# Attention outputs stored raw to DRAM instead of transposed on TensorE, and maxima tiles spread unevenly over a quad

## What was changed

`turn`, `o_keep` and the tile `attn` go. `oT` becomes two buffers, each of which SyncE stores raw (128 x 512) to a DRAM scratch. When a head is stored, GpSimd adds the four partition groups in DRAM with three accumulating DMAs, one after another (`sum_groups`). The sums are loaded to SBUF already transposed (`num`), the denominators as rows, which VectorE inverts, SyncE stores and loads again, broadcast over the 16 rows of a head (`rden`). In the output stage the projection reads `num` times `rden` directly as the stationary operand; transposes and copies there go too. The last head's upper half passes through DRAM while the attention stage still runs, its lower half at the head of the output stage. Apart from this, the maxima tiles of a quad, so far a quarter ahead of each score block, are laid ahead of the four blocks as two quarters, one, one, none.

```diff
-                oT = sb("oT", [P, CH], scope=scope)
+                oT = [sb(f"oT{q}", [P, CH], scope=scope) for q in range(2)]
...
+                TILE_SHARE = (0, 2, 3, 4, 4)
...
+                    def store(h, u):
+                        qt = QUADS[u][0]
+                        wait_apart(sp, "sp", o_copied, START + NCH * h + NCH - qt)
+                        sp.dma_start(o_dram[bass.ds(h, 1), :, qt * CH:(qt + 1) * CH].rearrange("h p s -> (h p) s"),
+                                     oT[qt % 2][:]).then_inc(o_stored[qt % 2], 16)
...
+                            if ends_tile(u):
+                                store(h, u)
+                            if qt % 2 == 0 and b == qt and not last:
+                                wait_apart(sp, "sp", pv_done, START + NQ * h + u + 1 + CREDIT)
+                                load(h + 2, j, slice(qt * CH, (qt + 2) * CH), loaded[j])
...
+                        if last and h == H - 1:
+                            sum_groups(pool, o_stored, o_summed, h, 2, slice(S // 2, S))
+                        else:
+                            sum_groups(pool, o_stored, o_summed, h, 4, slice(0, S))
...
-                        act.wait_ge(o_turned, START + q)
-                        act.copy(oT[:], psO[:]).then_inc(o_copied, 1)
-                    def o_keep(h, u):
-                        act.wait_ge(o_turned, START + NCH * h + NCH - qt)
-                        act.copy(attn[:, 4 * qt:4 * qt + 4, bass.ds(h, 1), :].rearrange("p b h d -> p b (h d)"),
-                                 psO[:, 0:P].rearrange("p (b d) -> p b d", b=4)[:, :, 0:VW]).then_inc(o_kept, 1)
+                        act.wait_ge(o_stored[qt % 2], START + 16 * (NCH // 2 * h + (NCH - 1 - qt) // 2))
+                        act.copy(oT[qt % 2][:], psO[:]).then_inc(o_copied, 1)
...
-                            pe.wait_ge(o_kept, START + NCH * h + NCH - 1 - qt)
+                            pe.wait_ge(o_copied, START + NCH * h + NCH - 1 - qt)
...
-                    def turn(h, u):
-                        pe.wait_ge(o_copied, START + NCH * h + NCH - QUADS[u][0])
-                        for b in range(4):
-                            ins = pe.matmul(psO[:, 32 * b:32 * b + 32], oT[:, b * P:(b + 1) * P], con("fold"), start=True, stop=True)
-                        ins.then_inc(o_turned, 1)
...
-                                for t, of_next in tiles[n * len(tiles) // 4:(n + 1) * len(tiles) // 4]:
+                                for t, of_next in tiles[TILE_SHARE[n] * len(tiles) // 4:TILE_SHARE[n + 1] * len(tiles) // 4]:
...
-                                if n == 1 and before_last and ends_tile(before_last[2]):
-                                    turn(before_last[0], before_last[2])
...
+        def sum_groups(pool, o_stored, o_summed, h, tiles, cols):
+            for q in range(2):
+                wait_apart(pool, "pool", o_stored[q], START + 16 * (NCH // 2 * h + tiles))
+            for g in (1, 2, 3):
+                pool.dma_start(o_dram[bass.ds(h, 1), 0:32, cols].rearrange("h p s -> (h p) s"),
+                               o_dram[bass.ds(h, 1), 32 * g:32 * g + 32, cols].rearrange("h p s -> (h p) s"),
+                               accum_op=ALU.add, max_dma_last_dim=8192).then_inc(o_summed, 16)
+                wait_apart(pool, "pool", o_summed, SUMS * h + (SUMS if cols.stop < S else 0) + 16 * g)
...
+        def load_num(eng, num, first, end, cols, arrived):
+            for half, lo, hi, rows in head_rows(first, end):
+                eng.dma_start(num[rows, half, cols], o_dram[lo:hi, 0:HD, cols]).then_inc(arrived, 16)
+        def load_rden(eng, rden, first, end, cols, arrived):
+            for half, lo, hi, rows in head_rows(first, end):
+                eng.dma_start(rden[rows, half, cols],
+                             rden_dram[lo:hi, cols].unsqueeze(1).to_broadcast([hi - lo, HD, cols.stop - cols.start])).then_inc(arrived, 16)
...
+                    sum_groups(pool, o_stored, o_summed, H - 1, 4, slice(0, S // 2))
...
+                    wait_apart(act, "act", o_summed, SUMS * (H + 1))
+                    last_den(act, den_last, 1, den_loaded)
+                    load_num(act, num, H - 1, H, slice(0, S // 2), rest_loaded)
+                    act.wait_ge(den_turned, START + 1)
+                    last_rden(act, den_last, 1, rden_stored)
+                    act.wait_ge(rden_stored, START + 16)
+                    load_rden(act, rden, H - 1, H, slice(0, S // 2), rest_loaded)
...
+                        dve.tensor_tensor(num[:, :, cols], num[:, :, cols], rden[:, :, cols], ALU.mult).then_inc(normed, 1)
...
+                        for b in range(2):
+                            at = (4 * c + 2 * p + b) * P
+                            for k in range(KD):
+                                ins = pe.matmul(psP[:, n % 4, b * D:(b + 1) * D], num[:, k, at:at + P], wp[:, k, :],
+                                                start=(k == 0), stop=(k == KD - 1))
```

More of the change, by code:

```diff
@@ L99, in const_layout @@
     for name, width in (("ident", P), ("tri", P), ("mult", 3 * NT), ("eid", E), ("grid", JG),
-                        ("block", NB), ("fold", 32), ("tok", NT), ("scan", TOPK * E * NT)):
+                        ("block", NB), ("tok", NT), ("scan", TOPK * E * NT)):
         at[name] = (cols, width)
@@ L116, in const_array @@
     put("ident", np.eye(P))
-    put("fold", (r[:, None] % 32 == np.arange(32)[None, :]) & (np.arange(32)[None, :] < VW))
     put("tri", r[:, None] < r[None, :])
@@ L176, in build @@
         y_dram = nc.dram_tensor("y_scratch", [NB * P, D], F32, kind="Internal").ap()
+        rden_dram = nc.dram_tensor("rden_scratch", [H, S], F32, kind="Internal").ap()
+        o_dram = nc.dram_tensor("o_scratch", [H, P, S], F32, kind="Internal").ap()
         cst = sb("cst", [P, CW])
@@ L205, in build @@
         expert_of = sb("expert_of", [P, NB], I32)
-        passed = {name: sem(f"passed_{name}") for name in ("sp", "pool", "dve")}
+        passed = {name: sem(f"passed_{name}") for name in ("sp", "pool", "dve", "act")}
         def wait_apart(eng, name, semaphore, value):
@@ L859, in _, with stage_attend @@
                     second(NB - 1, NI, 0)
-        def stage_attend(attn, side):
+        def stage_attend(num, rden, den_last, side, o_stored, o_summed, raw_loaded):
             scope = ExitStack()
@@ L881, in stage_attend @@
                 s_ready, exp_done, pv_done = sem("s_ready"), sem("exp_done"), sem("pv_done")
-                o_copied, o_turned, o_kept = sem("o_copied"), sem("o_turned"), sem("o_kept")
+                o_copied = sem("o_copied")
                 m_ready, m_done, m_chain = sem("m_ready"), sem("m_done"), sem("m_chain")
                 negm_copied, negm_loaded = sem("negm_copied"), sem("negm_loaded")
+                den_loaded, den_turned, rden_stored = sem("den_loaded"), sem("den_turned"), sem("rden_stored")
+                den_rows = sb("den_rows", [NCH * (H - 1), CH], scope=scope)
                 yg = [sb(f"yg{k}", [P, D], scope=scope) for k in range(TOPK)]
@@ L1001, in _ @@
                     negm(0, 0, late=True)
+                    def store(h, u):
[3 more added lines that the diff above has]
+                                     oT[qt % 2][:]).then_inc(o_stored[qt % 2], 16)
                     def step(h, j, i, last=False):
-                        for part in range(4):
-                            if part == 0:
+                        for u in range(NQ):
+                            qt, b = QUADS[u]
+                            if u == TURN_EARLY + 1:
@@ L1006, in step @@
                                 negm(j, 2 * h + 1, late=False)
-                            if part == 2 and not (isinstance(h, int) and h == H - 1):
+                            if u == TURN_LATE + 1 and not (last and h == H - 1):
                                 negm(1 - j, 2 * h + 2, late=True)
[L1009 to L1013, removed]
+                            if ends_tile(u):
+                                store(h, u)
@@ new lines, in step, with outputs_of @@
+                            if qt % 2 == 0 and b == qt and not last:
+                                wait_apart(sp, "sp", pv_done, START + NQ * h + u + 1 + CREDIT)
+                                load(h + 2, j, slice(qt * CH, (qt + 2) * CH), loaded[j])
+                            if last and h == H - 1:
+                                outputs_of(u)
+                    def outputs_of(u):
+                        if u == 10:
+                            sp.wait_ge(v_ready, START + H)
+                            wait_apart(sp, "sp", o_summed, SUMS * (H - 1))
+                            sp.dma_start(den_rows[0:NCH * (H - 1), :], o_dram[0:H - 1, HD, :].rearrange("h (c s) -> h c s", c=NCH)).then_inc(den_loaded, 16)
+                            load_num(sp, num, 0, H - 1, slice(0, S), raw_loaded)
+                        if u == 16:
+                            sp.wait_ge(den_turned, START + 1)
```

(140 more changed lines are left out.)

## The program it belongs to

```python
q, k, v = split(xn @ c_attn_w + c_attn_b)
scores  = einsum('bhqd,bhkd->bhqk', q, k) / sqrt(16)      # causal mask
attn    = softmax(scores, axis=-1)                        # minus the row maximum, exp, divide by the sum
# heads 0..2: attn times a factor per query row, divided by the row sum again
out     = einsum('bhqk,bhkd->bhqd', attn, v)              # heads side by side: (4096, 256)
out     = out @ c_proj_w + c_proj_b
```

## Where the time went without the edit

| | |
|---|---|
| time, median of 3 runs | 2463.23 us (2460.97 to 2464.57) |
| the profiled execution's own time | 2476.07 us |
| its span | 2474.4 us |
| TensorE busy | 2231.2 us, 90% |
| VectorE busy | 1568.0 us, 63% |
| ScalarE busy | 1368.2 us, 55% |
| GpSimd busy | 486.4 us, 20% |
| granted TensorE clock, mean | 0.941 of full speed |
| moved by DMA | 100.47 MB |

### Its profile

How to read it: one execution, slowest core, us unless ns; L and a number is a source line. 1 busy time by engine, 2 the same in 40 slices (tenths; PEclk the granted TensorE clock), 3 DMA queues, 4 the chain that set the end, 5 groups by cost and what they waited for, 6 DMA issues and landing times. The chain is left out here.

```text
span 2474.4 us, 56285 instructions
## 1 busy us (share of the span) xinstructions
PE 2231.2 (90%) x16851; PEld 1208.6 (49%) x16852; DVE 1568.0 (63%) x2931; ACT 1368.2 (55%) x2707; POOL 486.4 (20%) x644
## 2 busy tenths in 40 slices
PE   6565999999985999999999999999999999999997
PEld 5224999999971233433434333343343343443335
DVE  6522222222215998897897987988889789788604
ACT  1241111111110377786786776777778677678772
POOL 1372222232224002102022020120220211204000
PEclk9787999999995699998998998999999999999989
DMA  8693111111112001101001011010110110101002
GB/s 314 106 124 66 34 38 34 38 34 38 35 29 64 1 14 34 32 17 28 25 23 35 15 34 28 16 33 21 28 34 15 33 29 20 30 21 34 2 1 68
DMA packets 74412, 100.47 MB, mean 41 GB/s; under 512 B 16266, under 2 KB 54936, under 8 KB 73976
## 3 DMA queue, kind: packets, MB, share of 16 engines
q1 hardware_dynamic: 59880, 71.29, 11.6%
q0 software_dynamic: 10064, 21.94, 3.3%
q10 hardware_dynamic: 4224, 4.19, 0.5%
HBM read 70.70 MB, written 26.15 MB: 39 GB/s over the span
## 5 line engine op out<-in xcount | busy, mean ns | idle before, releaser
L1081 DVE TENSOR_REDUCE mxp<-psM 128x1 f32<-128x512 f32 (+2 forms) x2304 | 1316.4, 636 | 267.0 <-PE psM L1213 153.1
L1152 ACT ACTIVATE probs<-psS 128x512 f32<-128x512 f32 (+1 forms) x2192 | 1133.6, 592 | 326.4 <-PE psS L1233 304.4
L1233 PE MATMUL psS<-qa,ka 50*128 50x512 f16 (+3 forms) x2304 | 700.4, 374 | 45.4 <-ACT probs L1152 35.7
L1213 PE MATMUL psM<-ka,qa 48*128 48x512 f16 (+2 forms) x2304 | 677.8, 381 | 70.0 <-DMA ka<-qk_scratch 35.1
L1255 PE MATMUL psO<-probs,vh 128*32 128x512 f32 (+2 forms) x5056 | 598.6, 554 | 16.5 <-ACT attn L1165 15.6
L1213 PEld LDWEIGHTS psM<-ka,qa 48*128 48x128 f16 x2304 | 178.0, 94 | 589.1 <-DVE mxp L1081 452.8
L1233 PEld LDWEIGHTS psS<-qa,ka 50*128 50x128 f16 x2304 | 186.1, 94 | 208.4 <-ACT probs L1152 184.1
L822 PEld LDWEIGHTS psH<-xgT,w_now 128*128 128x128 f32 x2272 | 266.2, 193 | 3.6
L822 PE MATMUL psH<-xgT,w_now 128*128 128x128 f32 x2272 | 266.4, 276 | 0.0
L759 DVE COPY xgT<-psX 128x256 f32<-128x256 f32 x71 | 30.1, 424 | 351.2 <-PE psX L810 351.2
L1065 POOL COPY vh<-v_all 128x544 f32 x14 | 9.4, 669 | 1101.7 <-PE psO L1255 1101.7
(11 more groups left out here) (145 smaller groups left out, 1363.9 us busy)
## 6 DMA issues: line engine op xcount, KB each, us to landing
w_sb<-w SPq DMA_DIRECT2D x16, 1024.0 KB, 10.0
y_scratch<-wv SPq DMA_DIRECT2D x71, 128.0 KB, 1.7
qa<-qk_scratch SPq DMA_DIRECT2D x116, 64.0 KB
ka<-qk_scratch SPq DMA_DIRECT2D x116, 64.0 KB
w_sb<-x SPq DMA_DIRECT2D x8, 512.0 KB, 4.9
xn_scratch<-w_sb ACTq DMA_DIRECT2D x8, 512.0 KB, 5.2
qk_scratch<-s_st SPq DMA_DIRECT2D x16, 256.0 KB, 11.4
qk_scratch<-work SPq DMA_DIRECT2D x16, 256.0 KB, 10.2
```

What stands on the lines that cost most here:

```text
L1081: dve.tensor_reduce(mxp[:, i, c:c + 1], psM[:, slot, 0:tile_width(tile)], AX, ALU.max).then_inc(m_done, 1)
L1152: act.activation(probs[u % 2][:, m, 0:w], psS[:, n % RING, 0:w], ACT.Exp).then_inc(exp_done, 1)
L1213: ins = pe.matmul(psM[:, slot, 0:w], qa[jg][rows, i * P:(i + 1) * P], ka[jg][rows, c * CH:c * CH + w], start=True, stop=not diagonal, tile ...
L1233: ins = pe.matmul(out_at[:, col:col + w], ka[j][rows, kb * P:(kb + 1) * P], qa[j][rows, (qt + 1) * CH - w:(qt + 1) * CH], start=True, stop ...
```

## Forecast, written ahead of the run

No engine was taken as full in the attention stage: VectorE starves during TensorE's transposes and products, with its 83 us a head the floor. 2463 - 90 (15 heads) - 6 (last head) - 10 (output stage) = 2357 us, between 2315 and 2415.

## On the chip

Slower: a run takes 2.6% more time than it did.

The changed kernel takes 2524.57 us (median of 4 runs, 2519.63 to 2529.43) against 2462.1 us before: 1.0257 times as long, 95% interval 1.0228 to 1.0287. The forecast was 2357 us.

A forecast was written before the change was run, and what follows sets the result against it.

The forecast's parts named there:

- what the transposes cost TensorE: Attention heads: transposes hold back maxima matmuls 8 to 10 us of 98 a head; 6 us gained over 15 heads, 90 us.
- the output stage: After the heads, about 55 us: transposes and copies go, 33.9 us of projection matmuls stay; net gain about 10 us.
- Its 25 us for the last half head's store, sums and denominators: Output stage: store, three sums and denominators' round trip estimated at 25 us, beside some 20 us of first-half projections.
- during the heads the extra traffic is hidden: the DMA share is 0.09: Attention heads: added DMA traffic hidden, since the DMA share is 0.09; no time counted for it.
- the last head: End of the attention stage: this head has no maxima beside it; 6 us counted as gain there.
- Its strongest case for a slower kernel: Stores queue behind SyncE's head loads, hold ScalarE's copy; heads stay 98 us, end sums cost 20 us: 2483 us; slower 0.08.
- two maxima tiles at the head of each quad: Attention heads: two maxima tiles first in each quad refill VectorE right behind the products; no separate size given.

## Review

### Why the prediction was wrong

It forecast 2357 us and faster; measured were 2524.57 us, 2.6% slower.

**The main cause.** The new stores, loads and sums stand in the way of DMAs that the heads wait for, the shifts (the row maxima of the coming head, 4 KB each), the keys, and the stores that free ScalarE's tile buffers. Three places were shown, each by taking it away. The first alone is as large as the whole loss against the kernel before: with the late row-maximum shifts issued ahead of the store and the eight head loads of that quad, as they were before, the changed kernel took 2457.87 us, 66.7 us less, level with the kernel before. Without the two bulk loads of the first 15 heads it took 2490.8 us, 33.8 us less. With these two edits and the maxima tiles spread evenly it took 2369.28 us, and without the sums besides 2339.56 us, 29.7 us less again. The last two times are no goal that this change can reach as it is: both kernels leave out 7.7 MB of loads and the second the sums too, and the result needs them. The spread of the maxima tiles, the other half of the change, cost 23.9 us more: with the even spread alone the changed kernel took 2500.65 us.

**Right: what the transposes cost TensorE.** The prediction read 1.0 to 1.3 us for each of eight sets a head, 8 to 10 us, and counted on 6. With nearly every new wait removed a head took 91.4 us instead of 99.3: TensorE's busy time a head fell from 93.2 to 85.2 us, and its idle time stayed at 6.1 to 6.2. That is 7.9 us; the kernel that showed it leaves out the sums, which the change needs, and the spread of the maxima tiles.

**Right: the output stage.** It forecast 10 us less there. The stretch behind the last tile copy went from 54.5 to 45.9 us. Its 25 us for the last half head's store, sums and denominators had no row behind it, so that 25.6 us were measured is luck.

**Wrong: "during the heads the extra traffic is hidden: the DMA share is 0.09".** This is the step that failed. A share of 0.09 tells how much the DMA engines carry, not when a given transfer lands. The share only rose to 0.24, and TensorE still waited once a head, 4.1 us for the shifts and 2.7 us for keys. The shifts were late since SyncE sends in the order of the program: in one head they were ready at 1321.06 us and went out at 1330.30, behind a store and eight loads that took 5.5 us. Against the 6 us a head that the forecast counted as gain, a head lost 2.2. The reordering stood in the change: the late shifts used to be issued ahead of the loads of that part, and now they come one quad behind them.

**Wrong: the last head.** The prediction counted 6 us saved. Its strongest case for a slower kernel was the right one, stores that queue behind loads on SyncE and hold ScalarE's copy, but it placed that in every head, where ScalarE shows no such wait in 12 heads, and gave all slower outcomes 8%. It came true in the last head, behind 7.7 MB of bulk: ScalarE waited 31.2 us in two pieces, and the granted clock of TensorE fell to 0.50 while it had little to do. From the first copy of a finished tile in that head to the last it took 108.0 us instead of 76.1; without the bulk loads it took 65.4 us, so the saving was there and larger than forecast.

**Wrong: two maxima tiles at the head of each quad.** It was taken as a help, with no row for it. Alone on the kernel before, the spread made it 1.0123 times as long (1.0053 to 1.0192). It costs TensorE busy time, not idle time: 95.1 us a head instead of 93.2 in that kernel (where idle time fell by 1.4), 89.6 instead of 87.5 in the changed one, with as many matmuls. In both the weights of the score blocks wait nearly three times as long for ScalarE (9.6 us a head against 27.2 and 25.4). That the score blocks then run without a maxima matmul beside them is the likely reason, and isn't shown.

### What to carry to other kernels

When a change adds transfers, list what the issuing engine sends in order around each small transfer that compute waits for, and compare it with the order before; a store and eight loads ahead of four transfers of 4 KB cost 4.6 us a head here, over half of the 7.9 us that the transposes' removal was worth. A low DMA share is no argument: a small store behind megabytes in the same queue landed in 29.3 us instead of 3.1, and the runs here only show what leaving it out gives. Moving it behind the last small transfer, or to where nothing waits, is the step to try next. When a change has two halves, price each half from rows of its own.

### What the runs showed of the hardware

A store of 256 KB landed in 2.1 us in the median over the run, and in 38.6 us where 3.8 MB of loads had been issued ahead of it. One of 240 KB took 29.3 us behind 3.8 MB and 3.1 us without them. An accumulating DMA of 512 KB from DRAM to DRAM landed in 5.4 us and held GpSimd for 0.84 us.

Losses were not simply additive: three edits that gave 66.7, 33.8 and 23.9 us alone gave 155.3 us together. Part of it lies in TensorE's clock. In the changed kernel's trace from 932 to 2272 us TensorE waits 33 times for more than 1.5 us on a DMA or at the turn of the loop, and in the 5 us after each wait the granted clock is 0.50 to 0.67; 0.50 is the lower of its two levels, 1.2 GHz of 2.4. The kernel before has six such waits over its 13 heads, all at the turn of the loop, and 0.63 to 0.69 after them. Over the heads the mean went from 0.93 or 0.94 in the changed kernel to 0.98 with the three edits and 0.99 without the sums.
